# Graph network on one core: first chunks of the dense layers multiplied block by block, weights loaded in parts and earlier

## What was changed

In every dense layer the weights come in by one DMA for each block of 128 input features, each with a semaphore of its own. For the first chunk the loops are exchanged: input block outside, output block inside, so that block k is multiplied as soon as its weights and its ELU are there. ScalarE no longer waits for the weights before the ELU, and waits for the bias before the first result only; the table of Exp is loaded by a small activation right after the Sqrt. ScalarE and VectorE take the ELU of a block in alternation instead of all Exp first and all Relu after. In the projections the first tile of nodes waits for the ELU block by block. The weights of the two projections behind the first SAGE layer are loaded during that layer. The turns of GpSimd beside the second and third dense layer go from 20 and 21 to 19 and 19, so that three more are left for the experts.

```diff
--- before.py
+++ after.py
@@ -1317,6 +1317,7 @@
         self.mv = a.take(m, 2)
         self.g, self.b, self.scale, self.shift = (a.take(m) for _ in range(4))
         self.e = a.take(ELU_RING, CHUNK)
+        self.warm = a.take(1)
         self.loaded, self.step, self.asked, self.rooted, self.scaled, self.exp_done, self.split, self.lowered, self.done = (
             ph.sem(s) for s in ("norm_loaded", "norm_step", "root_asked", "root_ready", "scale_ready", "exp_done",
                                 "split_ready", "exp_lowered", "elu_done"))
@@ -1342,37 +1343,57 @@
     def act_scale(self, act):
         act.wait_ge(self.asked, 1)
         act.activation(self.scale, self.scale, ACT.Sqrt).then_inc(self.rooted, 1)
+        act.activation(self.warm, self.mv[:, 0, 1:2], ACT.Exp)
         act.wait_ge(self.scaled, 1)
 
     def act_chunk(self, act, n):
         at, cols = CHUNKS[n]
-        for f in range(self.m):
+
+        def exp(f):
             u = n * self.m + f
             if u >= ELU_RING:
                 act.wait_ge(self.done, u - ELU_RING + 1)
             act.activation(self.e[:, u % ELU_RING, 0:cols], self.h[:, f, at:at + cols], ACT.Exp,
                            bias=self.shift[:, f:f + 1], scale=self.scale[:, f:f + 1]).then_inc(self.exp_done, 1)
-        for f in range(self.m):
+
+        def keep(f):
             act.wait_ge(self.exp_done, n * self.m + f + 1)
             act.activation(self.h[:, f, at:at + cols], self.h[:, f, at:at + cols], ACT.Relu,
                            bias=self.shift[:, f:f + 1], scale=self.scale[:, f:f + 1]).then_inc(self.split, 1)
 
+        exp(0)
+        for f in range(1, self.m):
+            exp(f)
+            keep(f - 1)
+        keep(self.m - 1)
+
     def dve_chunk(self, dve, n):
         at, cols = CHUNKS[n]
-        for f in range(self.m):
+
+        def lower(f):
             u = n * self.m + f
             e = self.e[:, u % ELU_RING, 0:cols]
             dve.wait_ge(self.exp_done, u + 1)
             dve.tensor_scalar(e, e, 1.0, -1.0, ALU.min, ALU.add).then_inc(self.lowered, 1)
-        for f in range(self.m):
+
+        def add(f):
             u = n * self.m + f
             h, e = self.h[:, f, at:at + cols], self.e[:, u % ELU_RING, 0:cols]
             dve.wait_ge(self.lowered, u + 1)
             dve.wait_ge(self.split, u + 1)
             dve.tensor_tensor(h, h, e, ALU.add).then_inc(self.done, 1)
 
+        lower(0)
+        for f in range(1, self.m):
+            lower(f)
+            add(f - 1)
+        add(self.m - 1)
+
     def ready(self, pe, n):
         pe.wait_ge(self.done, self.m * n + self.m)
+
+    def first_ready(self, pe, k):
+        pe.wait_ge(self.done, k + 1)
 
 
 def ahead(elu, chunk, work):
@@ -1384,12 +1405,13 @@
         work(n)
 
 
-def dense(nc, name, products, bias, out, func, stats=None, beside=None, norm=None):
+def dense(nc, name, products, bias, out, func, stats=None, beside=None, norm=None, later=()):
 
 
     m = out.shape[1]
     with Phase(nc, name) as ph:
-        loaded = ph.sem("weights_loaded")
+        loaded = [[ph.sem(f"weights{i}_loaded{k}") for k in range(w.shape[1])] for i, (_, w, _) in enumerate(products)]
+        bias_loaded = ph.sem("bias_loaded")
         multiplied = ph.sem("multiplied")
         free = ph.sem("psum_free")
         elu = None if norm is None else NormElu(norm[0], ph, *norm[1:])
@@ -1401,19 +1423,32 @@
         def _(sp):
             if elu is not None:
                 elu.load(nc, sp)
-            for _, w, w_dram in products:
-                sp.dma_start(w, w_dram.rearrange("(k p) f -> p k f", p=LANES)).then_inc(loaded, 16)
+            for i, (_, w, w_dram) in enumerate(products):
+                for k in range(w.shape[1]):
+                    sp.dma_start(w[:, k, :], w_dram[k * LANES:(k + 1) * LANES, :]).then_inc(loaded[i][k], 16)
+            for s, to, of in later:
+                sp.dma_start(to, of).then_inc(s, 16)
 
         @block.tensor
         def _(pe):
-            pe.wait_ge(loaded, 16 * len(products) + 16)
             parts = [(rhs, w, k) for rhs, w, _ in products for k in range(w.shape[1])]
+            arrivals = [sem for of in loaded for sem in of]
             for n, (at, cols) in enumerate(CHUNKS):
+                if n == 0:
+                    for i, (rhs, w, k) in enumerate(parts):
+                        pe.wait_ge(arrivals[i], 16)
+                        if elu is not None:
+                            elu.first_ready(pe, k)
+                        for fo in range(m):
+                            last = pe.matmul(ps[:, fo, 0:cols], w[:, k, fo * LANES:(fo + 1) * LANES],
+                                             rhs[:, k, at:at + cols], start=(i == 0), stop=(i == len(parts) - 1))
+                            if i == len(parts) - 1:
+                                last.then_inc(multiplied, 1)
+                    continue
                 if elu is not None:
                     elu.ready(pe, n)
                 for fo in range(m):
-                    if n:
-                        pe.wait_ge(free, (n - 1) * m + fo + 1)
+                    pe.wait_ge(free, (n - 1) * m + fo + 1)
                     for i, (rhs, w, k) in enumerate(parts):
                         last = pe.matmul(ps[:, fo, 0:cols], w[:, k, fo * LANES:(fo + 1) * LANES],
                                          rhs[:, k, at:at + cols], start=(i == 0), stop=(i == len(parts) - 1))
@@ -1422,13 +1457,14 @@
         @block.scalar
         def _(act):
             with nc.allow_non_contiguous_dma(reason="a column of biases"):
-                act.dma_start(bias[0], bias[1].rearrange("(m p) -> p m", p=LANES)).then_inc(loaded, 16)
+                act.dma_start(bias[0], bias[1].rearrange("(m p) -> p m", p=LANES)).then_inc(bias_loaded, 16)
             if elu is not None:
                 elu.act_scale(act)
-            act.wait_ge(loaded, 16 * len(products) + 16)
 
             def evacuate(n):
                 at, cols = CHUNKS[n]
+                if n == 0:
+                    act.wait_ge(bias_loaded, 16)
                 for fo in range(m):
                     act.wait_ge(multiplied, n * m + fo + 1)
                     act.activation(out[:, fo, at:at + cols], ps[:, fo, 0:cols], func,
@@ -1453,11 +1489,11 @@
 
 
 def project(nc, name, ht, w, w_dram, out, bias=None, add=False, table=None, arrives={}, later=(), beside=None,
-            norm=None):
+            norm=None, given=None):
 
 
     with Phase(nc, name) as ph:
-        loaded = ph.sem("loaded")
+        loaded = ph.sem("loaded") if given is None else given
         multiplied = ph.sem("multiplied")
         added = ph.sem("added")
         step = ph.sem("dve_step")
@@ -1473,9 +1509,10 @@
         def _(sp):
             if elu is not None:
                 elu.load(nc, sp)
-            sp.dma_start(w, w_dram.rearrange("(k p) f -> p k f", p=LANES)).then_inc(loaded, 16)
-            if bias is not None:
-                sp.dma_start(bias[0], bias[1].unsqueeze(0).to_broadcast([P, D])).then_inc(loaded, 16)
+            if given is None:
+                sp.dma_start(w, w_dram.rearrange("(k p) f -> p k f", p=LANES)).then_inc(loaded, 16)
+                if bias is not None:
+                    sp.dma_start(bias[0], bias[1].unsqueeze(0).to_broadcast([P, D])).then_inc(loaded, 16)
             for s, to, of in later:
                 sp.dma_start(to, of).then_inc(s, 16)
             if table is not None:
@@ -1489,11 +1526,13 @@
         def _(pe):
             pe.wait_ge(loaded, 16 * n_loads)
             for t in range(NT):
-                if elu is not None and t % 4 == 0:
+                if elu is not None and t % 4 == 0 and t:
                     elu.ready(pe, t // 4)
                 if t >= 8:
                     pe.wait_ge(added, t - 7)
                 for k in range(ks):
+                    if elu is not None and t == 0:
+                        elu.first_ready(pe, k)
                     last = pe.matmul(ps[0:P, t % 8, 0:D], ht[:, k, t * P:(t + 1) * P], w[:, k, :],
                                      start=(k == 0), stop=(k == ks - 1))
                 last.then_inc(multiplied, 1)
@@ -2691,7 +2730,7 @@
         h1, h2, h3 = wide(Y_AT, 4), wide(X_AT, 8), wide(Y_AT, 4)
         w1, w2, w3, w4 = (weight(WEIGHTS_AT, k, f) for k, f in ((2, 512), (4, 1024), (8, 512), (4, 256)))
 
-        turns = {1: 5, 2: 20, 3: 21}
+        turns = {1: 5, 2: 19, 3: 19}
         row_bias = sb("row_bias", [P, D])
         before = None
         for i, (src, h, ws) in enumerate(((yt, h1, w1), (h1, h2, w2), (h2, h3, w3)), 1):
@@ -2762,12 +2801,15 @@
         a = tmp()
         ht = a.take(4, N)
         a = Arena(arena, LATER_AT, YT_AT)
+        rows_given, own_given = (ctx.enter_context(nc.semaphore(f"second_projections_loaded{i}")) for i in range(2))
         w1l, w1r, w2l, w2r = a.take(2, 512), a.take(2, 512), a.take(4, D), a.take(4, D)
         dense(nc, "L2g_hidden", [(agg_t, w1l, w["L2_gnn_W1l"]), (yt, w1r, w["L2_gnn_W1r"])],
```

(10 more changed lines are left out.)

## The computation

```python
def _L0_gnn_ref(x, edge_index, eps, W1, b1, g1, beta1, W2, b2, g2, beta2, W3, b3, g3, beta3, W4, b4):
    BN_EPS = 1e-05
    CHANNELS = [256, 512, 1024, 512, 256]

    def _bn(h, gamma, beta):
        m = h.mean(axis=0)
        v = h.var(axis=0)
        return gamma * (h - m) * jax.lax.rsqrt(v + BN_EPS) + beta
    src, dst = (edge_index[0], edge_index[1])
    agg = jax.ops.segment_sum(x[src], dst, num_segments=x.shape[0])
    h = (1.0 + eps) * x + agg
    h = jax.nn.elu(_bn(h @ W1 + b1, g1, beta1))
    h = jax.nn.elu(_bn(h @ W2 + b2, g2, beta2))
    h = jax.nn.elu(_bn(h @ W3 + b3, g3, beta3))
    return h @ W4 + b4

def sage(h, Wl, b, Wr):                       # inside _L2_gnn_ref
    agg = jax.ops.segment_sum(h[src], dst, num_segments=n) * inv_deg[:, None]
    return agg @ Wl.T + b + h @ Wr.T
h = jax.nn.relu(sage(x, W1l, b1, W1r))        # 256 -> 512
z = sage(h, W2l, b2, W2r)                     # 512 -> 256
...
edge_index = jnp.stack([src, dst])            # x is 3125 x 256, 50000 edges, all float32
x = x + _L0_gnn_ref(_layernorm(x, axis=-1), edge_index, L0_gnn_eps, ...)
x = x + _L0_ffn_ref(...)                      # 6 experts, the best 2 of each node
x = x + _L1_gnn_ref(_layernorm(x, axis=-1), edge_weight, ...)   # sum weighted by edge_weight
x = x + _L1_ffn_ref(...)
x = x + _L2_gnn_ref(_layernorm(x, axis=-1), edge_index, ...)
x = x + _L2_ffn_ref(...)
x = x + _L3_gnn_ref(...)
x = x + _L3_ffn_ref(...)
```

## Where the time went without the edit

| | us |
|---|---|
| median of 3 runs (lowest, highest) | 4875.07 (4873.02, 4890.16) |
| profiled execution, its span | 4879.46, 4877.7 |
| TensorE matmul busy | 3445.7 (71%) |
| GpSimd busy | 2536.6 (52%) |
| VectorE busy | 1947.9 (40%) |
| ScalarE busy | 674.2 (14%) |
| dense matmuls L1418 in the first graph layer, x1008 | 385.2 busy, 545 ns each |
| GpSimd edge weight sends L735, x392 (98 turns) | 657.4 busy, 371.6 idle before them |

### Its profile

How to read it: one execution, slowest core, us unless ns; L and a number is a source line. 1 busy time by engine, 2 the same in 40 slices (tenths; PEclk the granted TensorE clock), 3 DMA queues, 4 the chain that set the end, 5 groups by cost and what they waited for, 6 DMA issues and landing times. The chain is left out here.

```text
span 4877.7 us, 42137 instructions
## 1 busy us (share of the span) xinstructions
PE 3445.7 (71%) x14988; PEld 2415.1 (50%) x14988; DVE 1947.9 (40%) x3610; ACT 674.2 (14%) x1219; POOL 2536.6 (52%) x1927
## 2 busy tenths in 40 slices
PE   3534000798889719679898999899999539955990
PEld 3423000344334517568755445788655328844880
DVE  8977000232334576540185850335121273330006
ACT  0000000001445403200022001000233210001330
POOL 2887888566667566367650047783577600022005
PEclk9999999999999859889999999999899869967995
DMA  8223454452221228644201430244112114305663
GB/s 334 1 12 94 118 131 91 138 147 50 18 18 1 34 58 216 161 134 151 79 19 75 154 110 5 90 148 129 30 35 57 38 59 174 144 27 150 220 214 89
DMA packets 410810, 482.11 MB, mean 99 GB/s; under 512 B 230004, under 2 KB 340996, under 8 KB 399514
## 3 DMA queue, kind: packets, MB, share of 16 engines
q1 hardware_dynamic: 201260, 332.04, 20.4%
q0 software_dynamic: 170368, 33.97, 9.3%
q10 hardware_dynamic: 39016, 113.93, 6.2%
HBM read 343.22 MB, written 136.23 MB: 98 GB/s over the span
## 5 line engine op out<-in xcount | busy, mean ns | idle before, releaser
L375 POOL DMA_INDIRECT attention_edges_by_digit<-arena x562 | 611.1, 1087 | 566.5 <-DVEq L368 338.3
L735 POOL DMA_INDIRECT edge_weights<-arena x392 | 657.4, 1677 | 371.6 <-DMA edge_weights<-arena 206.7
L735 POOL DMA_INDIRECT edge_counts<-arena x392 | 631.3, 1611 | 224.9 <-issue 135.2
L1055 DVE TENSOR_TENSOR arena<-arena 128x2500 f32<-128x2500 uint16 (+2 forms) x128 | 346.2, 2704 | 595.7 <-PE L0g_sum_sum L990 182.5
L990 PE MATMUL L0g_sum_sum<-arena 125*128 125x500 f32 (+1 forms) x700 | 266.5, 542 | 416.1 <-DVE arena L1055 416.1
L1418 PE MATMUL L0g_mlp_out<-arena 128*128 128x500 f32 (+1 forms) x1008 | 385.2, 545 | 55.5 <-DVE arena L1372 43.0
L990 PEld LDWEIGHTS L0g_sum_sum<-arena 125*128 125x128 f32 x700 | 125.2, 191 | 553.0 <-DVE arena L1055 416.2
L2423 POOL DMA_INDIRECT arena<-gat_src_rows,arena x282 | 271.8, 964 | 157.0 <-issue 157.0
L1853 POOL DMA_INDIRECT arena<-results_by_expert,arena x100 | 131.6, 1316 | 418.6 <-issue 412.8
L1418 PEld LDWEIGHTS L0g_mlp_out<-arena 128*128 128x128 f32 x1008 | 182.0, 192 | 258.6 <-issue 246.0
L994 PE MATMUL L2g_sum_sum<-arena 125*125 125x256 f32 x1250 | 273.0, 382 | 11.1 <-DVE arena L1055 11.1
(11 more groups left out here) (440 smaller groups left out, 5161.2 us busy)
## 6 DMA issues: line engine op xcount, KB each, us to landing
arena<-edge_counts SPq DMA_DIRECT2D x240, 625.0 KB, 4.8
arena<-in_L_ffn_w SPq DMA_DIRECT2D x84, 512.0 KB, 4.5
edge_weights<-arena ACTq DMA_DIRECT2D x25, 1562.5 KB, 5.3
edge_counts<-arena ACTq DMA_DIRECT2D x24, 1562.5 KB, 34.5
arena<-edge_weights SPq DMA_DIRECT2D x30, 1250.0 KB, 5.5
arena<-in_L_ffn_expert_w SPq DMA_DIRECT2D x90, 256.0 KB, 3.1
arena<-rows_by_expert SPq DMA_DIRECT2D x70, 256.0 KB, 3.7
results_by_expert<-arena ACTq DMA_DIRECT2D x70, 256.0 KB, 4.4
```

The source lines that it names most:

```text
L375: pool.indirect_dma_start(table, bass.IndirectOffsetOnAxis(ap=self.slot[k][:, t:t + 1].bitcast(U32), axis=0), self.rec[k][:, t:t + 1], Non ...
L735: pool.indirect_dma_start(self.tables[k], bass.IndirectOffsetOnAxis(ap=self.idx[:, t:t + 1].bitcast(U32), axis=0), self.val[:, t:t + 1], N ...
L1055: dve.tensor_tensor(cells[:, k % n_f, 0:w], raw[:, k % n_raw, 0, 0:w], raw[:, k % n_raw, 1, 0:w], ALU.add).then_inc(converted, 1)
```

## A guess before measuring

Where the change acts, TensorE was taken to bound the kernel, with the wait before its first matmul removable. 11 + 15.9 + 1 - 1.5 = 26.4 us, rounded to 27 with the first layer's part, gave 4848 us, range 4840 to 4857.

## Measured

Faster: a run takes 0.67% less time than it did.

The kernel after took 4846.93 us (median of 7 runs, 4835.47 to 4856.32) beside 4880.97 us for the kernel before in the same 7 rounds (4871.18 to 4890.16). The ratio is 0.9933, 95% interval 0.9916 to 0.9950, which is 24 to 41 us of 4881 with 34 in the middle. The profiled execution took 4844.45 us with a span of 4841.9 us, 35.8 us less than the span before.

A forecast was written before the change was run, and what follows sets the result against it.

The forecast's parts named there:

- The earlier start: Second and third dense layer: TensorE's first matmul comes 11 and 15.9 us earlier, about 3 us after scale is ready.
- Both gains reach the end of their phases: Second and third dense layer: TensorE doesn't starve after its earlier start, so the 11 and 15.9 us shorten the phases.
- Since GpSimd's turns there are cut too: Second and third dense layer: GpSimd's shorter list of turns lets both gains, 11 and 15.9 us, reach the phase ends.
- 1 to 2 us lost beside the experts: Expert phase: three moved turns put GpSimd's last send near 2016, before the phase end; nearly full DMA queues cost this.
- the strongest way to the other side: Expert phase: weight loads share DMA engines with the sends, so it stretches by the three turns' whole 31 us, giving 4880 us.
- The term of 1.5 us: Expert phase: the loss subtracted in the sum for nearly full DMA queues, priced at 1 to 2 us.
- 1 us in the SAGE layers: SAGE layers: TensorE waits for W2l, but GpSimd's sends nearly fill the phases, so 1 of some 8 us is gained.
- First layer and last projection, under 1 us: First dense layer and last projection: GpSimd's five turns end about when TensorE does, so under 1 us is gained.

## Looking back

### Why the prediction was right in its time and where its terms were off

The main cause of the measured outcome is that TensorE's first matmul comes 10.3 us (second dense layer) and 15.9 us (third) earlier in its phase, and that nearly all of it reaches the end of the phase: 188.7 to 179.6 us and 194.5 to 179.3 us, 24.3 of the 34 us. Two runs with one half of the change each show both halves at work: with ScalarE free of the weights but the chunk multiplied as a whole, the two layers kept 13.4 us; with the first chunk multiplied block by block but ScalarE held until the weights had landed, 13.2 us. Both runs had GpSimd's shorter list.

- **The earlier start.** The forecast put TensorE's start 11 and 15.9 us earlier, from the wait for the weights, the table load and the ELU of a whole chunk. Measured within the phase: 10.3 and 15.9. Right to 0.7 us, and worked out from the right rows. The Exp table is part of it: where ScalarE was held, the table load began at 1234.22 and the Exp at 1235.51, 1.29 us on the path. The Trainium skill, on its page "ScalarE: Activation LUTs" in the section "What ACT_TABLE_LOAD costs", has about 1283 ns for the load and about 1380 ns for a drain on top. The load agrees with the 1.28 us here; no drain shows between load and Exp, so for this kernel the 1.29 us holds.
- **"Both gains reach the end of their phases."** Right to about 1 us, with a different loss in each layer. The second layer got 9.1 us of 10.3. After the earlier start the weight loads of TensorE stand 0.83 us apart up to 1237.2, at a granted clock of 0.52, and 0.42 us apart afterwards; where the chunk was multiplied as a whole and TensorE started at 1234.99, the slow spacing ended at 1237.6. About three more pairs of load and matmul at half rate cost 1.2 us. In the third layer the slow spacing was no longer than before, and all of the 15.9 us reached the end of the dense work. The 0.7 us missing there went to GpSimd: even with 19 turns the phase opened 1.0 us after the last statistics instead of 0.25, and 4.8 us after GpSimd's last send.
- **"Since GpSimd's turns there are cut too."** This half sentence carried most of the gain. With the turns back at 20 and 21 the kernel took 4864.4 us, and the two layers kept 6.3 of their 24.3 us, because GpSimd's last send of the third layer ended 9.6 us after the last dense work. The cut alone, in the kernel before, changed nothing (ratio 1.0000, 0.9986 to 1.0013).
- **1 to 2 us lost beside the experts, and the strongest way to the other side (their phase longer by 31 us).** Neither came. The forecast moved GpSimd's last send there to about 2016; with the turns alone moved it ended at 2017.2, still 20 us before the next phase opened. In the change it ended at 1988.7, 22 us before the opening, and the stretch took 206.9 us beside 208.0 before. The term of 1.5 us was too large by about that much.
- **1 us in the SAGE layers.** TensorE waited 9.4 us up to the weights of the first projection, and the forecast counted 1 of some 8 us since GpSimd fills these phases. The pair of traces shows 0.1 us (200.6 to 200.5), but over seven kernels with the same list the early loads are worth about 1 us (199.6 to 200.5 with them, 200.6 to 201.7 without). Why it is not more is shown: with 16 of GpSimd's 144 sends moved out, the same phases took 181.7 us.
- **First layer and last projection, under 1 us.** The first dense layer gained 2.0 us, and over the five kernels with the block order it took 47.7 to 49.2 us beside 49.7 to 50.1 in the three without. The last projection lost 1.6, but it took 57.2 to 60.4 us over eight kernels, with the whole change 60.4, 57.4 and 57.2, and in all of them GpSimd's last send ended only 2.4 to 3.1 us before the next phase, so this is scatter of GpSimd's turns there and no cost of the change.
- **The router's hidden layer, which the sum left out.** It goes through the same code and gave 4.0 us. It took 25.6 us in the three kernels whose first chunk is multiplied as a whole, and 21.4 to 21.6 in the five with the block order. TensorE starts 0.4 us earlier in it; the rest is its clock, with three chunks of 500 nodes at 3.7 us each before and one after, and a granted clock of 0.72 over the layer before and 0.91 after. It follows the block order in all eight traces; why the clock does so is open.
- **The gain as a whole.** 27 us was forecast, 34 measured (24 to 41). That the time of 4847 lies next to the forecast of 4848 is partly luck: the forecast counts from 4875.07, the median of three runs, and seven runs give 4880.97, so a base 6 us higher and a gain 7 us larger cancel. Beside the router's layer the sum didn't hold a stretch that the change doesn't touch. The norm and projection before the graph attention takes 35.8 us when TensorE is granted 1.2 GHz all through, and 23.1 us when it isn't. Of eight profiled kernels three had it slow: the kernel before, the kernel before with other turns, and the change without its early SAGE loads. The Trainium skill says on "TensorE: Matmul & The Clock Gate", in "What's actually happening", that the warm-up is "run-variable". These traces agree in kind, with 12.7 us between two executions of this stretch as its size here.
- **What that stretch does to the medians.** The run times say that it varies between executions of one kernel too: among 20 runs of the kernel before on one chip, 8 took 4866.95 to 4872.80 us and 12 took 4882.92 to 4887.57, with none between; on another chip the runs of that kernel spread from 4867.55 to 4892.94 without such a gap. A median falls on one level or the other. On the first of these chips the median before, 4884.27, is of the upper level, and with the chunk as a whole but ScalarE free the kernel was 26 us faster by the ratio, though the two layers kept only 13.4; against 4870.96, the median of the 8 faster runs, it was 14 us faster. With level held against level the change without its SAGE loads gains 26.4 us at the upper one (4857.0 beside 4883.35 for the kernel before with other turns, one execution each) and about 25 at the lower one (its three faster runs, 4842.83 to 4846.20, beside 4870.96), close to the forecast. The changed phases add up to about 31 us in the traces (24.3, the router's 4.0, 2.0 of the first layer, up to 1 of the SAGE layers); the difference is of the size by which stretches with the same code scatter, one of which took 883.3 to 890.2 us. Whether the change makes the high clock there more likely is open. Five of six kernels with all or parts of the dense change had it, and neither of two without. By the run times, 3 of 11 executions of the change, with or without its SAGE loads, took 4854.95 to 4857.00 us beside 4835.47 to 4847.97 for the others. But these counts are too small, and only the profiled executions show the stretch.

### What to carry to other kernels

Where a phase begins with an elementwise step on another engine, ask what holds that step as well as what holds the matmuls: freeing it and feeding the first chunk block by block were worth about half of the gain each. Before counting an earlier end, look at every list that runs beside the phase and at its last instruction, since a list that was a few microseconds short of the end takes the gain back; here even the shortened one cost the third layer 0.8 us. Moving work out of such a list pays only where the phase that receives it has room, and the room ends at the first instruction that waits for the list, not at the end of the phase. The experts had 50 us. The sum behind the SAGE layers had over 100 us between the last send of the list and its end, but VectorE needs the sorted edges in the middle of it, and 16 more sends left TensorE idle for 21.5 us. And before a difference of 10 us in a kernel of this length is given to a change, compare runs at the same level of the clock, or read the stretch itself.

### What the runs showed of the hardware

- Between the end of GpSimd's last indirect send and the opening of the next phase lay 5.1 us in the third dense layer with 21 turns (1594.53 to 1599.64), 4.8 us there with 19 (1578.02 to 1582.83), and 6.2 us in the first SAGE phase (2989.12 to 2995.3), with all other engines done. The Trainium skill, "Perfetto Trace Analysis", section "DMA Instruction — SWDGE (GPSIMD)", says that the profile's end of such an instruction is the end of descriptor generation and not of the transfer. The trace agrees in kind: a send of the edge weights is busy for 1.55 us and lands about 3.0 us after its issue. No run here shows what the rest of the 5 to 6 us is.
- A stretch of 50 transposes and 50 small matmuls (150 records), in which TensorE was busy 31.0 of 36 us by the profile, stayed at a granted clock of 0.50 in three kernels and had 0.84 in the mean in the change. Its length, 35.8 us, was the same within 0.1 us in all three, and 23.0 to 23.2 us in the other five.
- GpSimd's indirect sends stood 1.36 us apart in the mean in the SAGE phases and 1.71 us in the sum behind them. In the sum 20 of 101 took over 2 us, up to 3.3, where most took 0.96, and none of 144 in the SAGE phases did. The 20 long ones are those that ran beside one of VectorE's instructions that build a matrix for the sum (2.76 us each), and each of them ended 0.83 us after that instruction; with the shorter SAGE lists it was 22 of 22, in the kernel before 20 of 20. One pair from the change:

```profile
3264.67 2.76 DVE L1055 TENSOR_TENSOR arena<-arena 128x2500 f32<-128x2500 uint16 x1 [5.87 <-PE L2g_sum_sum L994]
3264.99 3.27 POOL L375 DMA_INDIRECT attention_edges_by_digit<-arena  x1 [0.30 <-issue]
```

- After TensorE had stood idle for 21.5 us in the sum, its granted clock was 0.64 in the next 8.5 us, and 0.99 in the 193 us before the wait; with the wait the same 1250 matmul records took 276.0 us, without it 272.0.
- The same dense layer of the router took 25.6 us in three kernels and 21.4 to 21.6 in five, by the clock in its second and third chunk (3.7 or 1.94 us each), where TensorE's first matmul came only 0.4 us earlier in the phase.
